# Attention and mixture-of-experts block: the last shared steps in another order, and stores issued at other places

**Trace summary.** One profiled execution on the slowest core, in us unless ns is written; L12 is line 12 of the kernel. 1 busy time (PEld: TensorE's weight loads), 2 busy tenths in 40 slices (PEclk: granted clock), 3 DMA queues, 4 the chain that ended last, 5 costly groups with the idle time before them and its releaser, 6 DMA issues.

```text
span 143.6 us, 2913 instructions
## 1 busy us (share of the span) xinstructions
PE 128.6 (90%) x860; PEld 101.8 (71%) x860; DVE 96.8 (67%) x435; ACT 70.2 (49%) x147; POOL 78.8 (55%) x110
## 2 busy tenths in 40 slices
PE   6999999999999999899999999989999999996000
PEld 2366666898767767879998997979999956565000
DVE  5035748668867997499579785782178574699970
ACT  3147346472366537573974435225464352217460
POOL 6400009302377887723776177577777787777440
PEclk9999999999999999999999999999999999999955
DMA  3499999999811111126443476658564385211145
GB/s 96 128 288 322 292 405 433 408 429 415 364 48 51 45 55 37 62 67 189 140 133 114 142 216 181 201 135 248 167 185 112 88 222 130 57 45 50 37 127 167
DMA packets 26256, 25.24 MB, mean 176 GB/s; under 512 B 2304, under 2 KB 23808, under 8 KB 25216
## 3 DMA queue, kind: packets, MB, share of 16 engines
q1 hardware_dynamic: 15696, 16.59, 34.7%
q0 software_dynamic: 2048, 4.20, 10.4%
q10 hardware_dynamic: 8496, 4.27, 10.1%
HBM read 9.91 MB, written 15.14 MB: 174 GB/s over the span
## 4 chain that ended last, share of the span: by engine, by line
PE 63%; DVE 9%; POOL 7%; issue 5%; SPq 4%; DMA 3%; ACT 3%; DVEq 2%; ACTq 0%; POOLq 0%
PE ps_z L1573 11%; PE ps_s L1641 11%; PE ps_s L1535 10%; POOL y_back L405 7%; PE ps_z L1664 7%; PE ps_t L1550 5%; PE ps_m L1506 3%; SPq L326 3%; PE ps_m L1670 3%; PE ps_s L1634 2%; PE ps_t L1611 2%; PE ps_s L1506 2%; PE ps_m L1510 2%; PE ps_m L1587 2%; ACT xs L573 2%
## 5 line engine op out<-in xcount | busy, mean ns | idle before, releaser
L394 POOL DMA_INDIRECT xs_scratch<-x,slots x32 | 31.6, 986 | 12.6 <-issue 9.1
L405 POOL DMA_INDIRECT y_back<-ys_scratch,rows_y x32 | 30.6, 955 | 11.1 <-issue 10.5
L369 POOL TENSOR_TENSOR rstd<-ve,minus_half 128x1 f32<-128x1 f32 (+1 forms) x13 | 7.9, 612 | 32.2 <-DVE ve L776 32.1
L1037 DVE TENSOR_TENSOR h<-silu,ps_s 128x512 f32<-128x512 f32 (+1 forms) x22 | 14.6, 664 | 12.2 <-PE ps_s L1641 5.8
L536 ACT ACTIVATE silu<-ps_s 128x512 f32<-128x512 f32 (+1 forms) x22 | 12.8, 584 | 16.3 <-PE ps_s L1634 9.6
L1573 PEld LDWEIGHTS ps_z<-v,pT 128*128 128x128 f32 x144 | 17.5, 192 | 3.5 <-issue 2.3
L1573 PE MATMUL ps_z<-v,pT 128*128 128x128 f32 x144 | 19.4, 280 | 0.2 <-issue 0.2
L1535 PE MATMUL ps_s<-kT,qT 128*128 128x512 f32 (+3 forms) x48 | 18.2, 492 | 0.0
L730 DVE TENSOR_REDUCE negmax<-ps_s 128x1 f32<-128x128 f32 (+7 forms) x16 | 12.0, 751 | 8.0 <-PE ps_s L1537 8.0
L502 ACT ACTIVATE probs<-ps_s,negmax 128x128 f32<-128x128 f32 (+7 forms) x16 | 11.9, 742 | 7.3 <-DVE negmax L730 7.0
L543 ACT COPY y_out<-ps_z 128x512 f32<-128x512 f32 (+1 forms) x14 | 7.9, 564 | 14.7 <-PE ps_z L1664 14.4
(11 more groups left out here) (145 smaller groups left out, 226.0 us busy)
## 6 DMA issues: line engine op xcount, KB each, us to landing
xs_scratch<-y_back SPq DMA_DIRECT2D x2, 4160.0 KB, 20.1
ys_scratch<-y_out ACTq DMA_DIRECT2D x11, 256.0 KB, 3.1
x_in<-xs_scratch SPq DMA_DIRECT2D x29, 64.0 KB
x_in<-xs_scratch SPq DMA_DIRECT2D x6, 256.0 KB, 3.3
xs<-in_x_dram SPq DMA_DIRECT2D x2, 512.0 KB, 6.7
ys_scratch<-y_out ACTq DMA_DIRECT2D x3, 192.0 KB, 2.4
xT<-in_xT_dram SPq DMA_DIRECT2D x2, 256.0 KB, 3.9
xT<-in_xT_dram SPq DMA_DIRECT2D x1, 512.0 KB, 6.8
```

The lines of the kernel that those rows point to most:

```text
L394: nc.gpsimd.indirect_dma_start(xs_dram[f // 2], bass.IndirectOffsetOnAxis(slots[:, f, k, t:t + 1], 0), x1[:, CT * f + t, :], None).then_in ...
L405: nc.gpsimd.indirect_dma_start(y_back[:, f, t, k, :], None, ys_dram[u], bass.IndirectOffsetOnAxis(rows_y[:, k, f, t:t + 1], 0)).then_inc(g ...
L1037: nc.vector.tensor_tensor(h[:, h_place(j), 0:w], silu[:, j % 2, 0:w], ps_s[:, j % 2, C:C + w], ALU.mult).then_inc(h_ready, 1)
```

**Timings so far.**

- time, median of 3 runs: 144.71 us (144.17 to 145.08)
- profiled execution: 145.37 us, span 143.6 us, granted clock 0.976
- TensorE busy: 128.6 us (90%)
- VectorE busy: 96.8 us (67%)
- GpSimd busy: 78.8 us (55%)
- ScalarE busy: 70.2 us (49%)
- chain that ended last: TensorE 63%, VectorE 9%, GpSimd 7%

**Computes.**

```python
x = layernorm(x + attention(x))                  # causal, 1024 tokens per batch, width 128
scores = softmax(x @ gate_w.T)
idx = top_k(scores + gate_bias, 2); weights = scores[idx]
for e in range(8):
    gate_e = sum(where(idx == e, weights, 0))
    y += gate_e * ((silu(x @ w1[e].T) * (x @ w3[e].T)) @ w2[e].T)
z = (silu(x @ sw1.T) * (x @ sw3.T)) @ sw2.T      # two shared experts, 2 x 128 inner columns
out = layernorm(x + y + z)
```

**Modification.** The shared steps now close in the order of chunks 1, 2, 3. ScalarE centres and scales 12 tiles (three parts) with one factor step; VectorE applies the last 4 (two parts). All stores of the output are issued by SyncE. VectorE's row of operations over the last six steps is written anew. The last `down` goes by halves of h: all four tiles of the first half, then a wait for the second. ScalarE issues the stores of groups 4, 5 and 13 earlier in its row, and copies xsT of group 6 after them. The warm-up operand is 128 columns wide, broadcast to 512.

```diff
-             ("r", 12, 0), ("r", 13, 0), ("s", 3, 0), ("s", 3, 1), ("s", 1, 0), ("s", 1, 1), ("s", 2, 0),
-             ("s", 2, 1)]
+             ("r", 12, 0), ("r", 13, 0), ("s", 1, 0), ("s", 1, 1), ("s", 2, 0), ("s", 2, 1), ("s", 3, 0),
+             ("s", 3, 1)]
...
-    FACTORS = [(8, 12), (12, 14), (14, 16)]
-    ACT_FACTORS = [(0, 8)]
-    PARTS = [(8, 12), (12, 14), (14, 15), (15, 16)]
-    ACT_PARTS = [(0, 4), (4, 8)]
+    FACTORS = [(12, 14), (14, 16)]
+    ACT_FACTORS = [(0, 12)]
+    PARTS = [(12, 14), (14, 16)]
+    ACT_PARTS = [(0, 4), (4, 8), (8, 12)]
...
@@ SyncE, behind the loads @@
+            store_scaled(0)
+            store_scaled(1)
+            store_scaled(2)
             store(0)
             store(1)
-            store(2)
-            store(3)
...
@@ ScalarE @@
             y_store(3)
+            y_store(4)
+            y_group_out(5)
+            y_store(5)
             xsT_out(6)
-            y_group_out(5)
-            y_store(4)
-            y_store(5)
...
             y_group_out(13)
+            y_store(13)
             silu_step(17)
             silu_step(18)
-            y_store(13)
             silu_step(19)
             silu_step(20)
+            centred(0)
             silu_step(21)
-            centred(0)
             nc.scalar.activation(act_dummy[:, 4:5], warm[:, 0:1], ACT.Sqrt)
+            centred(1)
             half_sd2_tiles(0)
-            centred(1)
+            centred(2)
             scaled(0)
-            store_scaled(0)
             scaled(1)
-            store_scaled(1)
+            scaled(2)
...
@@ VectorE, the row after the change from step 20 on @@
             h_step(20)
             routed_second(2, 2, 4)
             shared_sum(2, to=True)
             h_step(21)
             norm2_stats(2, last="shared")
             routed_first(3, 0, 2)
             norm2_mean(2)
             norm2_less_mean(2)
             shared_sum(3, 2, 4)
             newton2_inverse(0)
             routed_second(3, 0, 2)
             newton2_ratio(0)
             shared_sum(3, 0, 2, to=True)
             newton2_root(0)
             norm2_stats(3, last="shared")
             newton2_factor(0)
             norm2_mean(3)
             routed_first(3, 2, 4, to=True)
             norm2_var(3)
             routed_second(3, 2, 4)
             norm2_stats(4)
             norm2_mean(4)
             norm2_var(4)
             norm2_apply(0)
             norm2_apply(1)
...
@@ TensorE, down(j) of a shared chunk; by_step is true for the last one @@
-                    for t in range(CT):
-                        for k in range(SH):
-                            last = mm(ps_z[:, P * t:P * (t + 1)], h[:, h_place(STEP_OF["s", n, k]), P * t:P * (t + 1)],
-                                      ws[2][:, P * k:P * (k + 1)], start=k == 0, stop=k == SH - 1)
+                    for k, t in ([(k, t) for k in range(SH) for t in range(CT)] if by_step else
+                                 [(k, t) for t in range(CT) for k in range(SH)]):
+                        if by_step and t == 0:
+                            pe.wait_ge(h_ready, 1 + STEP_OF["s", n, k])
```

More of the change, by code:

```diff
@@ L85, in attention_moe_block @@
              ("s", 0, 1), ("r", 6, 0), ("r", 7, 0), ("r", 8, 0), ("r", 9, 0), ("r", 10, 0), ("r", 11, 0),
-             ("r", 12, 0), ("r", 13, 0), ("s", 3, 0), ("s", 3, 1), ("s", 1, 0), ("s", 1, 1), ("s", 2, 0),
-             ("s", 2, 1)]
+             ("r", 12, 0), ("r", 13, 0), ("s", 1, 0), ("s", 1, 1), ("s", 2, 0), ("s", 2, 1), ("s", 3, 0),
+             ("s", 3, 1)]
     STEP_OF = {(kind, n, s): j for j, (kind, n, s) in enumerate(STEPS)}
     Z_USES = [("r", 0), ("r", 1), ("r", 2), ("r", 3), ("r", 4), ("r", 5), ("s", 0), ("r", 6), ("r", 7),
-              ("r", 8), ("r", 9), ("r", 10), ("r", 11), ("r", 12), ("r", 13), ("s", 3), ("s", 1), ("s", 2)]
+              ("r", 8), ("r", 9), ("r", 10), ("r", 11), ("r", 12), ("r", 13), ("s", 1), ("s", 2), ("s", 3)]
     Z = {use: n for n, use in enumerate(Z_USES)}
     S_ORDER = [n for kind, n in Z_USES if kind == "s"]
-    FACTORS = [(8, 12), (12, 14), (14, 16)]
-    ACT_FACTORS = [(0, 8)]
-    PARTS = [(8, 12), (12, 14), (14, 15), (15, 16)]
-    ACT_PARTS = [(0, 4), (4, 8)]
-    ACT_CENTRED = [(0, 4), (4, 8)]
-    STATS = [(0, 4), (4, 8), (12, 14), (8, 12), (14, 16)]
+    FACTORS = [(12, 14), (14, 16)]
+    ACT_FACTORS = [(0, 12)]
+    PARTS = [(12, 14), (14, 16)]
+    ACT_PARTS = [(0, 4), (4, 8), (8, 12)]
+    ACT_CENTRED = [(0, 4), (4, 8), (8, 12)]
+    STATS = [(0, 4), (4, 8), (8, 12), (12, 14), (14, 16)]
     MEANS = [(t0, t1) for t0, t1 in STATS if any(a <= t0 and t1 <= b for a, b in ACT_PARTS)]
@@ L236, in attention_moe_block @@
         zeros = y_back[:, :, :, :, :].rearrange("p f t k d -> p (f t k d)")[:, 0:REGION // ZEROS]
-        warm = sb("warm", [P, C], bf16)
+        warm = sb("warm", [P, P], bf16)
         act_dummy = sb("act_dummy", [P, 5])
@@ L332, in store, with store_scaled @@
                              ).then_inc(stored, 16)
+            def store_scaled(k):
+                sp.wait_ge(o_by_act, k + 1)
+                t0, t1 = ACT_PARTS[k]
+                sp.dma_start(out.rearrange("b (t p) d -> p (b t) d", p=P)[:, t0:t1, :], o[:, t0:t1, :]
+                             ).then_inc(stored, 16)
             for u in range(NU):
@@ L474, in _ @@
             rstd2_tiles(1)
-            rstd2_tiles(2)
         @block.scalar
@@ L574, in scaled @@
                 last.then_inc(o_by_act, 1)
[L576 to L580, removed]
             act.wait_ge(warm_ready, 1)
@@ L1459, in _ @@
             h_step(16)
+            routed_second(1)
+            norm2_less_mean(0)
             h_step(17)
-            routed_second(1)
+            routed_first(2, 0, 2)
+            routed_second(2, 0, 2)
             h_step(18)
-            shared_sum(3)
+            shared_sum(1, to=True)
             h_step(19)
[L1465 to L1468, removed]
+            norm2_stats(1, last="shared")
+            routed_first(2, 2, 4)
+            norm2_mean(1)
+            norm2_less_mean(1)
             h_step(20)
-            routed_first(3, 0, 2, to=True)
+            routed_second(2, 2, 4)
+            shared_sum(2, to=True)
             h_step(21)
-            norm2_stats(1, last="shared")
-            routed_second(3, 0, 2)
[L1474 to L1478, removed]
+            norm2_stats(2, last="shared")
+            routed_first(3, 0, 2)
+            norm2_mean(2)
+            norm2_less_mean(2)
+            shared_sum(3, 2, 4)
+            newton2_inverse(0)
+            routed_second(3, 0, 2)
+            newton2_ratio(0)
+            shared_sum(3, 0, 2, to=True)
+            newton2_root(0)
             norm2_stats(3, last="shared")
-            routed_first(3, 3, 4, to=True)
+            newton2_factor(0)
             norm2_mean(3)
-            newton2_inverse(0)
-            norm2_mean(2)
-            newton2_ratio(0)
+            routed_first(3, 2, 4, to=True)
             norm2_var(3)
[L1486 to L1490, removed]
+            routed_second(3, 2, 4)
             norm2_stats(4)
@@ L1495, in _ @@
             norm2_apply(1)
-            norm2_apply(2)
-            norm2_apply(3)
         @block.tensor
@@ L1649, in down @@
                 kind, n, s = STEPS[j]
-                pe.wait_ge(h_ready, 1 + (j if kind == "r" else max(STEP_OF["s", n, k] for k in range(SH))))
+                by_step = (kind, n) == Z_USES[-1]
+                if not by_step:
+                    pe.wait_ge(h_ready, 1 + (j if kind == "r" else max(STEP_OF["s", n, k] for k in range(SH))))
                 use = Z[kind, n]
@@ L1657, in down @@
                     pe.wait_ge(ld_ws[2], 16)
-                    for t in range(CT):
-                        for k in range(SH):
-                            last = mm(ps_z[:, P * t:P * (t + 1)], h[:, h_place(STEP_OF["s", n, k]), P * t:P * (t + 1)],
-                                      ws[2][:, P * k:P * (k + 1)], start=k == 0, stop=k == SH - 1)
+                    for k, t in ([(k, t) for k in range(SH) for t in range(CT)] if by_step else
+                                 [(k, t) for t in range(CT) for k in range(SH)]):
+                        if by_step and t == 0:
+                            pe.wait_ge(h_ready, 1 + STEP_OF["s", n, k])
+                        last = mm(ps_z[:, P * t:P * (t + 1)], h[:, h_place(STEP_OF["s", n, k]), P * t:P * (t + 1)],
+                                  ws[2][:, P * k:P * (k + 1)], start=k == 0 and not (by_step and t),
+                                  stop=k == SH - 1 and not (by_step and t < CT - 1))
                 else:
@@ L1669, in _ @@
             for _ in range(WARM):
-                mm(ps_m[:, :], warm[:, 0:P], warm[:, :], start=True, stop=True)
+                mm(ps_m[:, :], warm[:, :], warm[:, :].unsqueeze(1).to_broadcast([P, CT, P]), start=True, stop=True)
             pe.wait_ge(ld_watt, 16)
```

**Effect.** Run time went up by 0.57%.

The changed kernel takes 145.75 us (median of 13 runs, 145.26 to 146.4), the kernel before, in the same series, 145.08 us (13 runs, 144.17 to 145.69). The ratio is 1.0057, 95% interval 1.0033 to 1.0080: slower by 0.57%, or 0.8 us of 145. Ratios are of the fast runs alone and differ a little from those of the medians, which are over all runs. The profiled execution of the changed kernel took 145.42 us with a span of 143.7 us.

The account below looks back on a forecast made before the run. TensorE sets the pace up to the last shared steps, then a serial finish on VectorE, ScalarE and the store queue. The end moves by 0 to 0.8 us: 144.71 less 0.4 is 144.3 us, range 142.8 to 145.6.

Parts of the forecast that it names:

- expected gain: Whole kernel: the end moves by 0 to 0.8 us, taken as 0.4 us off 144.71.
- The end: the step that failed: Finish on VectorE, ScalarE and the store queue: SyncE's last issue ends near 140.4 us, before at 140.36.
- The sum of the finish's stores: ScalarE's factor at about 135.0 us, three rounds of 1.28 us to near 139.0, SyncE's last issues to near 140.4.
- the gathers' 0.8: GpSimd's gather row: an earlier store frees up to 1.3 us, say 0.8; last gather from 132.59 to about 131.8.
- the second step that failed: ScalarE's first-unit stores: the first of the last two issued some 1.1 us sooner, with no cost set against it.
- The last product by halves: TensorE's last product starts on the first half of h, waits only for the second: about 0.9 us off its end.
- The way to be slower that was named: VectorE's longer row slips ScalarE's factor to about 136.1; third round and queued stores add 1.3 us: 146.0 us; slower 0.14.

**Why the prediction was wrong.**

The forecast was 144.3 us, a little faster than 144.71, with a range of 142.8 to 145.6. It came to 145.75 us beside 145.08 for the kernel before in the same series: no change over 1%, but slower, and outside the range. That the change stayed within 1 per cent, which the forecast held likeliest, is no support for its reasons: what gained and what cost were other things than it named. The 1.45 us between forecast and result are 0.37 us of the kernel before itself (145.08 in 13 runs, 144.71 in the first three), 0.67 us that the change costs, and 0.41 us of expected gain.

The main cause is twofold, and each half was run alone. The new finish (order of the shared steps, VectorE's row, the sharing out of the tiles) by itself made the kernel slower by 0.29% (0.05 to 0.52%); the moved stores of groups 4, 5 and 13, with the moved copy and the narrow warm-up operand, by themselves by 0.36% (0.12 to 0.61%); together 0.57%. In both kernels GpSimd is through some 5.3 us after its last factor, and the program ends with it; the new finish makes that factor later, not sooner, and the moved stores delay everything behind step 6, where VectorE waits longer for register loads.

- **The end: the step that failed.** The prediction summed the finish up to SyncE's last issue and let the stores set the end; GpSimd's closing, the DRAIN instruction with which an engine ends, is no term of that sum. In both kernels GpSimd sets the end: its DRAIN ends 5.3 to 5.4 us after its last factor, at about 143.4 us before and 143.5 after, while SyncE has seen all stores land at 142.8 and 141.9. With the last factors made on VectorE, and their square root left out, the changed kernel's ratio to before fell from 1.0057 to 0.9987, and that of the kernel before to 0.9969. The Trainium skill, page "VectorE: DVE Perf Modes", section "The DRAIN you can't avoid", gives about 12 ns, on all five engines, for the DRAINs that the runtime puts around a kernel. The DRAINs here carry a line of the program itself (L139): SyncE's lasted 13 ns, GpSimd's 6335 ns before and 6075 after, so that figure is not to be carried over to them.
- **What then costs time in the finish.** The last factor waits for VectorE, whose row is nearly without idle time from 129.8 to 137.3 us and has to pass the shared sums of chunk 3 and the Newton steps for ScalarE's factor first. Counted from VectorE's product of step 19, that factor ends after 13.94 us in place of 13.62, and the span after 19.53 in place of 19.13. With two adds, together 0.62 us, left out of that row the end came 0.60 us sooner.
- **The sum of the finish's stores, right in size, but not the end.** ScalarE's factor for 12 tiles was forecast at about 135.0 us and was ready at 134.74; three rounds were to end near 139.0 and ended at 138.44; the last issue was to end near 140.4 and ended at 139.92; 0.30 us of such differences are the profile's faster start. The sum itself gave no gain: 140.4 against 140.36 before. The forecast's 0.4 us was the middle between none and the gathers' 0.8, though the same lines say that the gathers no longer decide. Counted from step 19 all stores had landed 0.6 us sooner than before, and the closing hid it.
- **The gathers, near in size and without worth.** The last one was to begin near 131.8 us, 0.8 sooner, and began at 131.70; counted from step 19 it came 0.59 sooner (7.53 us in place of 8.12), so that 0.30 of the 0.89 us by which the profile shows it sooner are luck, its faster start. And the end before did not hang on it: with the stores moved alone it stood 0.69 us sooner behind step 19, and the span from there was 19.16 us against 19.13.
- **The moved stores were taken to be free: the second step that failed.** The prediction put nothing against issuing them sooner. Moving group 4's store alone lengthened SyncE's register loads of the second unit's table from 1.5 to 2.1 us; VectorE's went from 1.56 us before to 2.37 in the changed kernel. The product of step 7 came 6.1 us behind that of step 6 in all five kernels with the moved store, 5.2 to 5.6 in the three without. Five steps later it is 23.01 to 24.03 us against 22.73 to 23.24, on the average 23.6 against 23.0: about 0.6 us stay, but the two groups overlap. From there to step 19 all eight profiles agree within 0.02 us. The time of group 4's store alone could not be resolved (ratio 1.0015, 0.9987 to 1.0043), so that it costs all of the 0.36% is argued from the traces, not shown; the part of group 5's store and of the copy was not run alone.
- **The last product by halves: right in kind, too large.** Starting on the first half of h was to take 0.9 us off the product's end. Counted from step 19 the product ended 0.22 us sooner (7.79 us against 8.01): the wait of 0.84 us for h went, and a wait of 0.61 us for VectorE's shared sum of chunk 2, which frees the accumulator, came in its place.
- **The way to be slower that was named did not happen.** It was that VectorE's longer row would hold ScalarE's factor back to 136.1 us; that factor was ready at 134.74. The longer row did hold a factor back, but GpSimd's last one, by 0.32 us counted from step 19.

**What to carry to other kernels.**

Look at the closing line of every engine before summing a finish: the engine that works last is not always the one whose closing ends last. Here GpSimd closed some 5.3 us after its last work in all eight profiles, so its last work should come early or go to another engine. A store issued sooner is not free: look for what else runs while it transfers; here register loads of 1.5 us took 2.1. When single profiles differ at their start for no reason of the change, count each stage from a record inside the same profile.
